# Side work moved from VectorE to GpSimd in a four-layer cross-attention kernel, with a new order of the steps

### What does this kernel compute?

```python
# x, ctx: (16, 128, 256) f32; four layers in a row, all attending to the same ctx
def reference(x, ctx, mask0, mask1, mask2, ...):
    # L0: grouped attention, 32 heads of 8 on 8 key heads, + x, layer norm, gamma, beta
    s = q @ k.T / sqrt(8) + mask0;  x = layernorm(softmax(s) @ v @ Wo + bo + x) * gamma + beta
    # L1: 16 heads of 8 over the 256 channels; the context is normalised in a masked way too
    x = x * mask1;  xn = (x - mean) / sqrt(var + eps) * mask1
    x = x + attention(xn, ctx, key mask from mask1) ...
    # L2: 16 heads of 16, normalised context c_hat = (ctx - mean) * rstd, key mask mask2, gated residual
    x = x + tanh(gate) * (softmax(q @ k.T + mask2) @ v @ Wo)
    # L3: RWKV block: xn = ln(x); sx = shift(xn, first column from ctx) - xn; five mixes x5
    #     scan over time: s_t = w_t * s_(t-1) + k_t v_t, starting state s0 from ctx; group norm, gate, Wo
    #     then ln, shift, feed-forward with relu^2 and sigmoid gate
    return x
```

### What was edited?

The mask columns, `CH`, `XM1`, the first rows of `A3` and the first columns of `XNT` are computed by GpSimd; the operations and their sizes are the same. New semaphores (`mk_set`, `column_set`, `s0_set`) tell VectorE when they are there. All four order strings are new: VectorE has 130 steps where it had 138, GpSimd 44 where it had 36, and TensorE's string has 115 "w" where it had 112. The strings themselves are left out below.

```diff
@@ -61,10 +61,10 @@
 MIX_TILES = (3, 2)
 
 ORDER = {
...
 }
 
 
@@ -78,14 +78,14 @@
     "act_l1": "hi1q kt2_sb sq1:2 o_raw1:2 mean_sq std1",
     "act_l2": "hi2q x2_sb exp_done2:4 o_raw2 ot2_sb",
     "act_l3": "xxt3:2 wd3 vrep3:1 ew3:2 ws3 keys3 vrep3b:1 r3 vrep3c:2 values3 g3_sb sums3_sb:2 gstd3 yt3_sb kk3:2 tr3",
-    "dve_l0": "lo0:2 qt0_sb kt0_sb c_var max_read0:4 nm0 c_hat m0_sb n_valid kt1_sb o_norm0 var0 x1",
-    "dve_l1": "lo1q qt1_sb xm1 max_read1:8 nm1 m1_sb mean1 o_norm1 var1 x2",
+    "dve_l0": "lo0:2 qt0_sb kt0_sb c_var max_read0:4 nm0 m0_sb n_valid kt1_sb o_norm0 var0 x1",
+    "dve_l1": "lo1q qt1_sb max_read1:8 nm1 m1_sb mean1 o_norm1 var1 x2",
     "dve_l2": "lo2q qt2_sb max_read2:2 nm2 m2_sb o_norm2 x3",
     "dve_l3": "sx3 xm3 t53:1 xw3 t53b:2 ruk3 gt3 pr3_last gvar3 y3 x4 sx4 xkr3:2 kk3b:2 done",
-    "pool_l1": "c_rstd rstd0 xn1",
+    "pool_l1": "c_rstd c_hat rstd0 xm1 xn1",
     "pool_l3": "x53:4 pr3:3 gw3 xr3",
 }
-ALONE = ("m0_in xc_in mx_in out_stored opened mask_set mask_odd m_split lo1k lo2k exp_scores0 exp_done0 pv_done0 "
+ALONE = ("m0_in xc_in mx_in mk_set s0_set column_set out_stored opened mask_set mask_odd m_split lo1k lo2k exp_scores0 exp_done0 pv_done0 "
          "exp_scores1 exp_done1 pv_done1 exp_scores2 pv_done2 xh3 xh3_t xnt3 var3 rstd3 a3 sc3 dve pool").split()
 PLACE = {name: 0 for name in ALONE}
 GROUP = {name: name for name in ALONE}
@@ -1126,9 +1126,23 @@
                     pool.wait_ge(sem[ready], at(ready, k))
                     tt(dst, src, NHALF[:, 0:1], ALU.pow).then_inc(sem[done], 1)
 
+                pool.wait_ge(km_in, 16)
+                pool.tensor_scalar(KM[:, c, :], KMR[:, c, :], 1.0, NEG, ALU.subtract, ALU.mult).then_inc(sem["pool"], 1)
+                pool.tensor_copy(MK[:, c, :], KMR[:, c, :]).then_inc(sem["mk_set"], 1)
+                pool.wait_ge(sem["pool"], own("pool"))
+                pool.tensor_copy(KN1[:, c, :, 3 * HD1].rearrange("p (a h) -> p a h", a=NC),
+                                 KM[:, c, 0:NC, None].broadcast_to([P, NC, H1])).then_inc(sem["lo1k"], 1)
+                pool.tensor_copy(KN2[:, c, :, 3 * HD2], KM[:, c, NC:NC + 1].broadcast_to([P, H2])).then_inc(sem["lo2k"], 1)
+                yield
                 rsqrt(RSTDC[:, c, :], VEC[:, c, :], "c_var", "c_rstd")
+                pool.wait_ge(sem["c_rstd"], at("c_rstd", 1))
+                pool.tensor_scalar(CH[:, c, :], XC[:, c, 1, :], MVC[:, c, 0:1], RSTDC[:, c, :], ALU.subtract, ALU.mult).then_inc(sem["c_hat"], 1)
                 yield
                 rsqrt(RSTD[:, c, :], VE[:, c, :], "var0", "rstd0")
+                yield
+                pool.wait_ge(sem["x1"], at("x1", 1))
+                pool.wait_ge(sem["mxf"], at("mxf", 1))
+                tt(XM1[:, c, :], X1[:, c, :], MXF[:, c, :], ALU.mult).then_inc(sem["xm1"], 1)
                 yield
 
                 pool.wait_ge(sem["sq1"], at("sq1", 2))
@@ -1153,7 +1167,13 @@
                 yield
 
 
+                pool.wait_ge(small_in, 16)
+                pool.tensor_copy(XNT[:, c, :, 0], lane_small(c, NC * S3 + NC, NC)).then_inc(sem["column_set"], 1)
+                yield
                 rsqrt(RSTD[:, c, :], VE[:, c, :], "var3", "rstd3", 1)
+                yield
+                pool.wait_ge(sem["pv_done2"], 4)
+                pool.tensor_copy(A3[c][:, :, :, 0], lane_small(c, 0, NC * S3).rearrange("p (n d) -> p d n", n=NC)).then_inc(sem["s0_set"], 1)
                 yield
                 for k in range(1, 5):
                     if k == 1:
@@ -1162,6 +1182,8 @@
                         pool.wait_ge(sem["t53b"], at("t53b", k // 2))
                     tt(X5[c][:, k], X5[c][:, k], XNT[:, c, :, 1:T + 1], ALU.add).then_inc(sem["x53"], 1)
                     yield
+                pool.wait_ge(sem["sx3"], at("sx3", 1))
+                pool.tensor_copy(XNT[:, c, :, 0], lane_small(c, NC * S3, NC)).then_inc(sem["column_set"], 1)
                 pool.wait_ge(sem["r3"], at("r3", 1))
                 for i in range(S3 // 2 - 1):
                     pool.wait_ge(sem["sc3"], i + 1)
@@ -1265,21 +1287,10 @@
                 dve.wait_ge(sem["m_split"], own("m_split"))
                 tt(part(2), NR[:, c, :], part(1), ALU.subtract).then_inc(sem["nm0"], 1)
                 yield
-                dve.wait_ge(sem["c_rstd"], at("c_rstd", 1))
-                ts(CH[:, c, :], C, MVC[:, c, 0:1], RSTDC[:, c, :], ALU.subtract, ALU.mult).then_inc(sem["c_hat"], 1)
-                yield
                 dve.wait_ge(sem["m0_t"], at("m0_t", 1))
                 dve.tensor_copy(flat(QT[:, c, :, :]), bank(2).bitcast(F16)).then_inc(sem["m0_sb"], 1)
                 yield
 
-                dve.wait_ge(km_in, 16)
-                ts(KM[:, c, :], KMR[:, c, :], 1.0, NEG, ALU.subtract, ALU.mult).then_inc(sem["dve"], 1)
-                own("dve")
-                then(dve.tensor_copy(MK[:, c, :], KMR[:, c, :]))
-                dve.wait_ge(set_pool, 1)
-                dve.tensor_copy(KN1[:, c, :, 3 * HD1].rearrange("p (a h) -> p a h", a=NC),
-                                KM[:, c, 0:NC, None].broadcast_to([P, NC, H1])).then_inc(sem["lo1k"], 1)
-                dve.tensor_copy(KN2[:, c, :, 3 * HD2], KM[:, c, NC:NC + 1].broadcast_to([P, H2])).then_inc(sem["lo2k"], 1)
                 dve.wait_ge(sem["mxf"], at("mxf", 1))
                 dve.reciprocal(SM[:, c, 2:3], SM[:, c, 2:3]).then_inc(sem["n_valid"], 1)
                 yield
@@ -1329,9 +1340,6 @@
                 yield
                 dve.wait_ge(sem["qt1_t"], at("qt1_t", 1))
                 dve.tensor_copy(flat(QT[:, c, :, :]), bank(0).bitcast(F16)).then_inc(sem["qt1_sb"], 1)
-                yield
-                dve.wait_ge(sem["x1"], at("x1", 1))
-                tt(XM1[:, c, :], X1[:, c, :], MXF[:, c, :], ALU.mult).then_inc(sem["xm1"], 1)
                 yield
                 for n in range(8):
                     a, j0, p = n // 4, 2 * ((n // 2) % 2), n % 2
@@ -1359,6 +1367,7 @@
                 rsb = rs[:, :, :, :, None].broadcast_to([P, 4, 2, 4, HD1])
                 heads = lambda tile: tile[:, c, :, :].rearrange("p a (t j d) -> p t a j d", t=4, d=HD1)
                 then(dve.reciprocal(rs, o[:, :, :, :, 2 * HD1]))
+                dve.wait_ge(sem["mk_set"], 1)
                 then(tt(rs, rs, MK[:, c, None, 0:NC, None].broadcast_to([P, 4, NC, 4]), ALU.mult))
                 tt(heads(MEAN), o[:, :, :, :, 0:HD1], rsb, ALU.mult).then_inc(sem["mean1"], 1)
                 tt(heads(EX2), o[:, :, :, :, HD1:2 * HD1], rsb, ALU.mult).then_inc(sem["o_norm1"], 1)
@@ -1413,14 +1422,11 @@
                     dve.wait_ge(sem["rstd3"], k)
                     ts(XH3[:, c, :], src, MV[:, c, 0:1], RSTD[:, c, :], ALU.subtract, ALU.mult).then_inc(sem["xh3"], 1)
 
-                def first_column(col):
-
-                    then(dve.tensor_copy(XNT[:, c, :, 0], lane_small(c, NC * S3 + NC * col, NC)))
-
                 def shift(k, w, b, done):
 
                     dve.wait_ge(sem["xh3_t"], k)
                     then(ts(XNT[:, c, 1, 1:T + 1], bank(k + 1)[:, 0:P], vec(w, 1), vec(b, 1), ALU.mult, ALU.add))
+                    dve.wait_ge(sem["column_set"], k)
                     dve.wait_ge(sem["xnt3"], k)
                     tt(SX[:, c, :, :], XNT[:, c, :, 0:T], XNT[:, c, :, 1:T + 1], ALU.subtract).then_inc(sem[done], 1)
                     dve.wait_ge(sem[done], at(done, 1))
@@ -1428,8 +1434,6 @@
                 dve.wait_ge(sem["x3"], at("x3", 1))
                 yield from norm3(X3[:, c, :], 1)
                 dve.wait_ge(small_in, 16)
-                first_column(1)
-                yield
                 shift(1, "ln1w", "ln1b", "sx3")
                 for n in range(NC):
                     last = stt(XM[c][:, n, :], SX[:, c, n, :], vec("maax", n), XNT[:, c, n, 1:T + 1], ALU.mult, ALU.add)
@@ -1446,9 +1450,7 @@
                         tt(X5[c][:, 0], X5[c][:, 0], XNT[:, c, :, 1:T + 1], ALU.add).then_inc(sem["xw3"], 1)
                     yield
 
-                then(dve.tensor_copy(A3[c][:, :, :, 0], lane_small(c, 0, NC * S3).rearrange("p (n d) -> p d n", n=NC)))
-                first_column(0)
-                yield
+                dve.wait_ge(sem["s0_set"], 1)
                 dve.wait_ge(sem["ws3"], at("ws3", 1))
                 dve.wait_ge(sem["keys3"], at("keys3", 1))
                 keys = KV3[c][:, 0, :].rearrange("p (n t) -> p n t", n=NC)
```

More of the change, by code:

```diff
@@ L63 @@
 ORDER = {
[L64 to L67, removed]
+    "pe": "0wwww1wwwwww00www0w0wwww001010w1wwww010010ww110wwwww00w1ww0w0001010000w101w01w00011110011100ww01101101w01w0w0111w01w0w10ww110w1100wwwwww1www001www0w100w1w00w10ww100w0101w0w0110101w0w11w1110111110011111w11010001ww0w0w101101000011ww0101ww1w01www101w001000010001010001111111110000001w1w0101111w1www1ww0wwwwwwwwwwwww1www100w1ww0w00w0111111",
+    "act": "0000011001001001001100010001100111001101110111111000000000010000011110110111101111111001010111000000111101010001000100011111110100101101100001111011",
```

(2 more changed lines are left out.)

### Where does the old version spend its time?

The page is one execution under the profiler, slowest core; times in us unless marked ns, Lnnn a source line. Parts: engine busy times, 40 slices in busy tenths (PEclk is TensorE's granted clock), DMA queues, the critical chain, the costliest instruction groups (busy, mean ns, idle before and its releaser), DMA issues.

```text
span 168.4 us, 3158 instructions; the slowest of 8 cores (167.0 to 168.4 us)
## 1 busy us (share of the span) xinstructions
PE 142.7 (85%) x1228; PEld 86.5 (51%) x1240; DVE 122.5 (73%) x255; ACT 92.0 (55%) x191; POOL 40.8 (24%) x75
## 2 busy tenths in 40 slices
PE   6989988989989899999967888889999843986972
PEld 2665654656545444433444555478886621432751
DVE  5069999647899999710159875667799999978762
ACT  2259799976832656898777266316616451026210
POOL 8500010001000000484000000116359470340640
PEclk9999999999999999999999999999999996599999
DMA  5999991000000000000000000000000000000001
GB/s 159 157 288 278 345 301 30 0 2 0 4 0 0 4 0 0 0 4 0 4 0 0 0 4 0 0 6 2 2 0 0 4 0 0 0 0 0 0 4 62
DMA packets 3749, 6.99 MB, mean 42 GB/s; under 512 B 1203, under 2 KB 2451, under 8 KB 3478
## 3 DMA queue, kind: packets, MB, share of 16 engines
q1 hardware_dynamic: 3444, 6.75, 14.1%
q10 hardware_dynamic: 290, 0.04, 0.2%
HBM read 6.52 MB, written 0.26 MB: 40 GB/s over the span
## 4 chain that ended last, share of the span: by engine, by line
PE 45%; DVE 35%; ACT 8%; issue 6%; POOL 3%; POOLq 0%; DVEq 0%; ACTq 0%
PE PB L357 11%; PE PB L841 7%; DVE NM L1339 5%; DVE NM L1253 5%; PE PB L573 4%; PE PB L381 4%; PE PB L580 4%; DVE PROB L1464 3%; PE PB L730 3%; PE PB L386 2%; ACT PROB L980 2%; DVE PROB L1460 2%; POOL KT L1182 2%; ACT L857 2%; PE PB L676 1%
## 5 line engine op out<-in xcount | busy, mean ns | idle before, releaser
L841 PE MATMUL PB<-OPEN 128*128 128x512 bf16 (+1 forms) x101 | 28.3, 365 | 2.3 <-DVE ONES L1194 1.5
L980 ACT ACTIVATE PROB<-PB 128x512 f32<-128x512 f32 x32 | 17.8, 598 | 5.3 <-PE PB L573 5.2
L1127 POOL TENSOR_TENSOR RSTD<-VE,NHALF 128x1 f32<-128x1 f32 x6 | 3.5, 583 | 66.8 <-DVE VE L1222 66.8
L1339 DVE TENSOR_REDUCE NM<-PB 128x4 f32<-128x1024 f32 x16 | 18.7, 1217 | 0.3 <-PE PB L556 0.2
L841 PEld LDWEIGHTS PB<-OPEN 128*128 128x128 bf16 x112 | 10.0, 101 | 12.1 <-issue 6.5
L850 ACT ACTIVATE PB<-M 128x512 f32<-128x512 f32 (+1 forms) x18 | 14.0, 789 | 2.4 <-PE PB L393 2.2
L850 ACT ACTIVATE QN<-PB 128x512 f16<-128x512 f32 (+2 forms) x14 | 7.4, 536 | 14.5 <-PE PB L789 5.8
L1168 POOL TENSOR_TENSOR PROB<-PROB,OTT 128x512 f32<-128x512 f32 x6 | 8.9, 1490 | 12.3 <-DVE PROB L1464 12.3
L1464 DVE TENSOR_TENSOR_SCAN PROB<-WS,PROB 128x512 f32<-128x512 f32 x8 | 11.1, 1382 | 0.3
L850 ACT ACTIVATE OTT<-PB 128x512 f32<-128x512 f32 (+1 forms) x16 | 8.4, 523 | 4.1 <-PE PB L357 2.2
L928 ACT ACTIVATE PROB<-PB 128x512 f32<-128x512 f32 x16 | 9.3, 595 | 2.0 <-PE PB L463 1.7
(11 more groups left out here) (219 smaller groups left out, 313.4 us busy)
## 6 DMA issues: line engine op xcount, KB each, us to landing
W<-in_wall SPq DMA_DIRECT2D x1, 2272.0 KB
W<-in_wall SPq DMA_DIRECT2D x1, 1024.0 KB, 11.0
XC<-in_xc_in SPq DMA_DIRECT2D x2, 256.0 KB, 8.0
BCR<-in_bcast SPq DMA_DIRECT2D x1, 512.0 KB, 10.7
FQ<-in_first_q SPq DMA_DIRECT2D x1, 384.0 KB, 3.3
FKV<-in_first_kv SPq DMA_DIRECT2D x1, 256.0 KB, 3.7
M<-in_masks SPq DMA_DIRECT2D x2, 128.0 KB, 5.3
CXT<-in_turned SPq DMA_DIRECT2D x1, 256.0 KB, 6.4
```

The costliest lines, as they stand in the source:

```text
L841: mm(free, OPEN[:, 0:P], OPEN[:, 0:free.shape[-1]], start=True, stop=True)
L980: act.activation(PROB[:, c, u % 8, :], bank(u % 2), ACT.Exp).then_inc(sem["exp_done1"], 1)
L1339: dve.tensor_reduce(NM[:, c, 16 * a + 8 * p:16 * a + 8 * p + 8].rearrange("p (t u) -> p u t", u=4)[:, j0:j0 + 2, :], pair(2 * (n % 2)).rea ...
```

### What were the times without the change?

| what | before |
|---|---|
| median of the timed runs | 170.2 us |
| the profiled execution: its time | 170.19 us |
| the profiled execution: span of the slowest core | 168.4 us |
| busy: PE | 142.7 us (85%) |
| busy: DVE (VectorE) | 122.5 us (73%) |
| busy: ACT (ScalarE) | 92.0 us (55%) |
| busy: POOL (GpSimd) | 40.8 us (24%) |
| chain that ended last, by engine | PE 45%, DVE 35%, ACT 8%, issue 6%, POOL 3% |

### What was predicted before the run?

VectorE was taken to bound the kernel in three stretches where the change acts, with TensorE setting the pace between. Chain steps of 2.57 us, less about a third, left 1.8 us: 168.4 us, range 165.8 to 170.9 us.

### Did it help?

The edit hardly moved the run time (-0.41%).

The changed kernel takes 169.58 us against 170.15 us before, timed in turn: ratio 0.9959, 95% interval 0.9945 to 0.9973. That is faster by 0.4%, or 0.7 us in 170.15 by the ratio, where 1.8 us were forecast: the time lies in the stated range, the gain is far smaller than forecast.

What follows compares the result with a forecast made beforehand.

Steps and rivals of the forecast that it cites:

- the sum of the chain's links: Context 0.24, longest mask column 0.24, masked input 0.33, first state rows 0.58 and first column 1.18 us: 2.57 us.
- three stretches bound by VectorE: Score maxima around 13 to 28 us and 44 to 58 us, scans and group norm around 124 to 153 us.
- only a third off: About a third of 2.57 us taken back for stretched VectorE work, stalls that only move and the new order, leaving 1.8 us.
- The early part: Moved steps on the chain: normalised context 0.24 us, longest mask column 0.24 us, masked input 0.33 us.
- The copies, 1.76 us of the sum: First state rows 0.58 us and first column 1.18 us on VectorE's chain, called the prize.
- largely a stall by GpSimd's work: Column copy: 0.17 us with GpSimd idle, 1.18 us beside its tile addition; part could fall on VectorE's next step.
- the tile addition of 1.64 us: GpSimd work that the prediction said was under way while VectorE's column copy took 1.18 us.
- a small debit: The new order, one of three items sharing the third taken back from 2.57 us; no size of its own.
- The way to the other side: Two scalings and two maskings on GpSimd stall VectorE some 3.9 us, ending near 171.5 us; chance of slower 0.19.

### Why was the prediction wrong?

The direction was right and the size was not: 1.8 us were forecast, and the whole change brought 0.7 us (169.58 us against 170.15 us, ratio 0.9959, 0.9945 to 0.9973).

**Main cause of the gain.** The copies of the first state rows and of the feed-forward's first column in layer 3 left the stretch of the scans on VectorE. With the state rows and first columns moved alone and the order untouched, the kernel took 169.54 us against 170.16 us (ratio 0.9968). With VectorE still making the two copies, but ten us earlier, it took 169.6 us against 170.05 us, the same ratio. So in the old order GpSimd was not needed for the gain. In the new order, the kernel with the rows and columns put back on VectorE took 170.25 us, slower than before by 0.1%; their move makes the difference between that (1.0013) and 0.9959, some 0.9 us. Second comes the masked input, which brings some 0.5 us, but only in the new order. The new order costs 0.7 us of this where the side work stays on VectorE.

**The step that failed: the sum of the chain's links.** The prediction named three stretches bound by VectorE, summed the steps that the chain passed through, 2.57 us, and took only a third off. With all the moves and the old order the kernel took 169.77 us against 170.16 us (ratio 0.9976): those 2.57 us brought 0.4 us before the order was touched. The reading was right for the time of each link and wrong for its worth. A chain tells what ended last, not how close the next wait was.

**The early part, 0.81 us of the sum, was worth nothing as such.** Context, mask columns and masked input moved alone gave 170.11 us against 170.16 us (ratio 1.0001). VectorE came 0.38 us early to its copy at 24 us and waited 0.37 us for ScalarE there; the gap that the first lane's masked input left at 44.5 us became a wait of 0.26 us for ScalarE, and the second lane's at 60 us a wait of 0.24 us for TensorE. Only under the new order did this group bring some 0.5 us, and there it is the masked input alone: in the trace its two removals put VectorE 0.17 and 0.33 us ahead, while context and mask columns left 0.03 us.

**The copies, 1.76 us of the sum, were worth 0.5 us in the old order and 0.9 us in the new one.** The prediction said that they were largely a stall by GpSimd's work, and that part of the stall could fall on the next step. This is the largest term that was mis-sized. In the old order, with the copies gone, the next scan took 2.21 us in place of 1.22 us, and the rest ended in a wait of 0.93 us for a TensorE and ScalarE hand-over ahead of the group norm. In the run with all the moves and the old order the group norm began at 136.47 us, just as before. What counted came later: one product of 0.42 us in place of 0.83 us, and a shorter step before it, since GpSimd's tiles were over sooner. One row was misread on the way: the tile addition of 1.64 us from 128.78 us was over at 130.42 us, before the column copy began at 130.51 us, so it stood beside the copy of the state rows. Beside the column copy stood GpSimd's product of 1.26 us from 130.39 us. The reading as a stall holds with that row in its place.

**The new order was booked as a small debit; what it is worth depends on the moves.** The new order with all the side work on VectorE took 170.9 us (ratio 1.0042). Counted from there, the account in 170.1 us is +0.7 us for the order, about -0.5 us for masks, context and input, and about -0.9 us for the rows, -0.7 us in all; the three terms are steps from one measured kernel to the next, so their sum is the measured change by construction. Part of the 0.7 us can be the place of the side work: with the order alone the second lane's masked input stood ahead of a copy of VectorE that it followed before. Counted the other way, all the moves brought 0.4 us under the old order, and the new order adds some 0.3 us on top of them, with intervals that overlap; beside the moves no debit showed. Why the new order costs time without the moves was not settled by a run. The forecast took about a third, 0.8 us, off the 2.57 us; 1.9 us had to come off, and the order is not where they went.

**The way to the other side** was that whole tiles on GpSimd stall VectorE in its tight stretches for 3.9 us. It did not come: the context took GpSimd 1.23 us and the masked input 0.73 us a lane, and moving this group alone, with the order untouched, cost nothing (ratio 1.0001).

**What the stalls are.** In these traces VectorE's scan of 128x512 takes 1.22 us with GpSimd idle and up to 2.22 us beside its tile work; a copy of 128x2 takes 0.17 us and up to 1.17 us; a copy of 128x16 takes 0.17 us and up to 1.25 us; and the 128x512 product that GpSimd does in 1.27 us took it up to 2.29 us beside a scan. VectorE's 128x508 product with an operand in PSUM kept 0.65 to 0.69 us throughout. In the kernel before, the column copy began at 130.51 us and ended at 131.68 us, just after GpSimd's product of 1.26 us from 130.39 us had ended at 131.65 us. The Trainium skill, in "SBUF — State Buffer", section "SBUF: two separate sides", says that GpSimd and VectorE take turns on a port pair, held for a whole instruction, when VectorE works in a two-port mode or reads two tensors from SBUF while GpSimd reads SBUF too. The traces agree: instructions with two SBUF tensors, and the copies, were drawn out by up to 1.1 us, and the one with a PSUM operand was not. That GpSimd's work is the cause was read from the overlap and from the copy's 0.17 us in a quiet place; no run took GpSimd's tiles out of the stretch.

### What carries over to other kernels?

Before a link of a chain is counted as gain, look for the wait that is hidden behind it: take the link away in thought, and see whether the next instruction's inputs from other engines were there by then. Here waits such as those of 0.37, 0.26 and 0.24 us behind masks, context and masked input took up all that their move freed in the old order. An instruction that is long only because another engine holds it can leave the stall behind when it goes, so its length in the trace is not its worth: undisturbed, the two copies would be 0.34 us of the 1.76 us, and the gain was 0.5 us in the old order and 0.9 us in the new one. Try first to move such an instruction to a quiet place on its own engine, and when an order was made for a changed kernel, time the order and the change apart.

### What did the runs show of the hardware?

A copy of two elements a partition took 0.17 us on VectorE and 1.17 us beside GpSimd's tile product. The same copy on GpSimd took 0.19 us in a quiet place and 1.12 us beside VectorE's scan of 2.21 us, so moving it did not make it immune. The scaling of a 128x256 tile took 1.23 us on GpSimd against 0.40 us on VectorE, and the product 0.73 us against 0.41 us. VectorE's busy time says little of the time: with the same moves it was 120.6 us in the new order and 118.8 us in the old one, at ratios of 0.9959 and 0.9976.
